# Layer-1 scores of the second query block as three passes over high and low halves, with new issue orders

**Profiler page.** How to read it: one execution, slowest core, us unless ns; L and a number is a source line. 1 busy time by engine, 2 the same in 40 slices (tenths; PEclk the granted TensorE clock), 3 DMA queues, 4 the chain that set the end, 5 groups by cost and what they waited for, 6 DMA issues and landing times.

```text
span 325.6 us, 5196 instructions; the slowest of 8 cores (322.9 to 325.6 us)
## 1 busy us (share of the span) xinstructions
PE 312.5 (96%) x1556; PEld 236.3 (73%) x1556; DVE 235.1 (72%) x672; ACT 163.5 (50%) x395; POOL 168.0 (52%) x181
## 2 busy tenths in 40 slices
PE   8889989999999999999999999999999999999991
PEld 8566976658777667888887676678888767666760
DVE  1798996969699779655573678787446367989973
ACT  3337374454355456667765342546766534325430
POOL 0034575655955458854465560584634545029941
PEclk9999999999999999999999999999999999999997
DMA  2690333491200822210000000486000000046701
GB/s 56 190 355 10 72 107 83 68 266 71 66 1 2 224 71 62 67 32 0 2 1 18 1 0 8 140 199 181 3 0 2 2 0 0 10 122 197 220 13 32
DMA packets 13151, 24.07 MB, mean 74 GB/s; under 512 B 2036, under 2 KB 3444, under 8 KB 12868
## 3 DMA queue, kind: packets, MB, share of 16 engines
q1 hardware_dynamic: 12708, 23.41, 25.5%
q10 hardware_dynamic: 416, 0.33, 0.5%
HBM read 23.05 MB, written 0.69 MB: 73 GB/s over the span
## 4 chain that ended last, share of the span: by engine, by line
PE 76%; DVE 11%; issue 4%; DMA 3%; ACT 2%; POOL 1%; DVEq 1%; POOLq 0%; ACTq 0%
PE bank L320 13%; PE bank L322 12%; PE bank L321 12%; PE bank L755 11%; PE bank L690 4%; PE bank L654 4%; PE bank L678 3%; PE bank L653 2%; PE bank L692 2%; PE bank L518 2%; DMA resid<-in_xT 2%; PE bank L580 2%; DMA raw<-in_w_l 2%; DVE scratch L1198 1%; DVE hid L1170 1%
## 5 line engine op out<-in xcount | busy, mean ns | idle before, releaser
L1456 POOL TENSOR_TENSOR hid<-hid,row_w 128x512 f32<-128x512 f32 x63 | 83.1, 1329 | 52.1 <-DVE hid L1355 34.2
L968 ACT ACTIVATE hid<-bank 128x512 f32<-128x512 f32 x74 | 44.2, 598 | 70.6 <-PE bank L322 48.8
L320 PE MATMUL bank<-x_hi,ffn_hi 128*128 128x512 f32 x148 | 70.0, 473 | 0.3 <-DVE hid L1355 0.3
L1349 DVE SCALAR_TENSOR_TENSOR hid<-hid,bank 128x512 f32<-128x512 f32 x74 | 50.4, 682 | 22.0 <-ACT hid L968 21.7
L322 PE MATMUL bank<-x_hi,ffn_lo 128*128 128x512 f32 x148 | 58.2, 393 | 0.0
L321 PE MATMUL bank<-x_lo,ffn_hi 128*128 128x512 f32 x148 | 58.0, 392 | 0.0
L755 PE MATMUL bank<-hid,ffn_dn 128*128 128x512 f32 x114 | 56.4, 594 | 0.0
L1355 DVE TENSOR_TENSOR hid<-bank,hid 128x512 f32<-128x512 f32 x64 | 44.0, 687 | 3.2 <-PE bank L322 1.8
L1444 POOL TENSOR_TENSOR scratch<-scratch 128x128 f32<-128x128 f32 x64 | 30.8, 507 | 27.9 <-DVE scratch L1331 27.8
L320 PEld LDWEIGHTS bank<-x_hi,ffn_hi 128*128 128x128 f32 x148 | 27.8, 188 | 14.9 <-issue 6.8
L321 PEld LDWEIGHTS bank<-x_lo,ffn_hi 128*128 128x128 f32 x148 | 27.9, 189 | 9.1 <-issue 5.3
(11 more groups left out here) (202 smaller groups left out, 582.5 us busy)
## 6 DMA issues: line engine op xcount, KB each, us to landing
row_w<-cw_dram SPq DMA_DIRECT2D x64, 128.0 KB, 3.4
raw<-in_w_ffn SPq DMA_DIRECT2D x18, 256.0 KB, 2.7
row_w<-cw_dram SPq DMA_DIRECT2D x16, 256.0 KB, 7.2
ffn_dn<-in_w_dn SPq DMA_DIRECT2D x1, 1280.0 KB, 11.0
raw<-in_w_l SPq DMA_DIRECT2D x3, 384.0 KB, 8.4
ffn_dn<-in_w_dn SPq DMA_DIRECT2D x1, 1088.0 KB, 15.3
late_sb<-in_late SPq DMA_DIRECT2D x1, 696.0 KB, 6.1
resid<-in_xT SPq DMA_DIRECT2D x2, 256.0 KB, 5.0
```

Of the source, the lines that this page charges most:

```text
L320: nc.tensor.matmul(out_, w_hi, m_hi, start=start, stop=False, **more)
L968: nc.scalar.activation(hid[:, n % HELD, :], f_bank(n, 0)[:], ACT.Tanh, scale=0.5).then_inc(th_ready, 1)
L1349: nc.vector.scalar_tensor_tensor(out=h, in0=h, scalar=1.0, in1=f_bank(n, 0)[:], op0=ALU.add, op1=ALU.mult).then_inc(s_ready, 1)
L1456: nc.gpsimd.tensor_tensor(h, h, row_w[:, row, :], ALU.mult).then_inc(w_ready, 1)
```

**Old kernel.**

| What | Before |
|---|---|
| Time, median of 3 runs | 326.97 us (326.1 to 327.55) |
| Span of the profiled execution, slowest core | 325.6 us |
| Spans of the 8 cores | 322.9 to 325.6 us |
| TensorE matmuls, busy | 312.5 us (96%), 1,556 instructions |
| VectorE, busy | 235.1 us (72%) |
| ScalarE, busy | 163.5 us (50%) |
| GpSimd, busy | 168.0 us (52%) |
| Chain that ended last, share of TensorE | 76% |
| L653, scores of the first query block | 12.9 us, 64 instructions |
| L654, scores of the second query block | 19.1 us, 64 instructions |

**Computes.**

```python
q = (x @ Wq + bq).reshape(Bsz, Tlen, NUM_HEADS, HEAD_DIM)
kv = x @ Wkv + bkv
k, v = (kv[..., :HEAD_DIM], kv[..., HEAD_DIM:])
...
q = q + pe[None, None, :, :]
k = k + pe[None, :, :]
scores = jnp.einsum('bhqd,bkd->bhqk', q, k) * scale
scores = jnp.where(causal[None, None, :, :], scores, jnp.finfo(scores.dtype).min)
probs = jax.nn.softmax(scores, axis=-1)
attn = jnp.einsum('bhqk,bkd->bhqd', probs, v)
```

**Patch.** The second query block's scores become three passes over halves of the queries and keys. For each group, ScalarE makes a high half of the keys once and of each head's second-block queries (two sequences, 256 columns); VectorE subtracts it to make the low half. The halves lie in `hid_hi` and `hid_lo`: the keys in the first buffer, the queries of two heads in the second. The first query block's scores stay as they were. TensorE waits, at the first sequence of a head, for its low half. The strings of all five engines are laid anew; the new threads are Q and q on ScalarE and H and h on VectorE. Of the strings only those of TensorE and ScalarE are shown.

```diff
--- before.py
+++ after.py
@@ -120,29 +120,29 @@
...
 PE_ORDER = (
     "AAAAABaAAMAaAaAAxAABBBxxxxxxxxBxxxBxBbBBBBbxbyxFFFBFBxFFEFEFyFFFEEyFFFyFFyFFyyyyFyyFFFFyyFFFEEFEFFEy"
-    "FFFyFFEFEEFEyEFFEFFEEEFEEFEFFECFEFFFFEFFCEFFFCFFCFFCFFCCFFFCCFFCCFCCFcCCucCCucCCucCCucCCucCCuCcCCucC"
-    "CEucCEcuCCucCFuCcFCucFFucEucEucFFuFFuEEEFEFFFuEFuEEFFFEFEEEEuFFDFFEFFFFEDFFFEDDDFFFDDDDFFDDFDDFDDdFD"
-    "DdDDdDvDvDdvDvdDDdvDdDDvdDDvDdvDDvDdFDdvDdFvdvEdvEdvFdvFvFFvEEEFEFFFvEFvEEFFFFFFFEEvFFEEEFFNFFFFEFFE"
+    "FFFyFFEFEEFEyEFFEFFEEEFEEFEFFECFEFFFFEFFCFEFFFCCFFCFFFCFCCFCFCFCCFCFCcCCucCCFCcCuCcuCucCECcCuCcCCucu"
+    "CCucCEcCFCCucuFCEcuCFcuFcEucuFcuFuFFuEEEEFFFFuEFuEEFFEEFEFEEuFFFDFFFEFFFDEFEFDDDFFDDDDFFDDFDFDFDDdDD"
+    "FDDdDvDdvDdDvdDDvdvDdDDvdDDvDdvDvDDdFFdDvdDvdEvdvEdvFdvFvFFvEEEFEFFFvEFvEEFFFFFFFEEvFFEEEFFNFFFFEFFE"
     "FEFFFEEFFEFEFFFFFFEEFFFFEEEEEEEEENN"
 )
 ACT_ORDER = (
-    "AAAAABgaaMmXmXCmaBaBBWxWWWWnWbnxWnxWFxFnWWxnFFWbybFFFFHFHFWWFFFHFyFHyFFyHFHyXFFHFHXFWFFWCFFCWFFWCFFW"
-    "CCFFCCWcCcucuCcucuCcucuCcuccucFuFcucuWcuccuuFuFuWFFWuFFuuFFuFFFDFDFFDFDDDDFdFDddvDvddvdDvdvDvdvddvdv"
-    "ddvdvdvdvFvFvvFFvFFvvFFFFvFFFHFNFHFFHFHFHFFHFFHHNN"
+    "AAAAABgaaMmXmXCmaBaBBWxWWWWnWbnxWnxWFxFnWWxnFFWbybFFFFHFHFWWFFFHFyFHyFFyHFHyXFFHFHXFWFFWCFFCFFWCWFQF"
+    "FCCQCCWFcQCcucQWuCccuQCucucQFuCcucQuccuQcucQFWuccuuFcuuFuWFFuFFuuFFuFFFDFFDWDFqqDDFDDFqdDddqvDddvqdv"
+    "DFvdvqDvdvdqvddqvddqvdvvdvdFvFvvFFvFFvvFFFFvFFFHFNFHFFHFHFHFFHFFHHNN"
 )
...
@@ -250,6 +250,14 @@
             (P, GT), (P, 2, GT), (P, TILES, L1_HEADS * P), (P, HELD_P, SC), (P, 2, SC),
             (P, HELD_P, 2), (P, HELD_P, 2), (P, HELD_P, 2))
 
+        k_hi, k_lo = hid_hi[:, 0, :], hid_lo[:, 0, :]
+
+        def second_block(h):
+
+            whole = qT[:, h % 2, :].rearrange("p (s b c) -> p s b c", s=SEQS, b=2)[:, :, 1, :]
+            c = slice(h % 2 * SEQS * P, (h % 2 + 1) * SEQS * P)
+            return whole, *(half_[:, 1, c].rearrange("p (s c) -> p s c", s=SEQS) for half_ in (hid_hi, hid_lo))
+
 
         x_loaded = [sem(f"x_loaded{g}") for g in range(GROUPS)]
         wl0_loaded, early_loaded, late_loaded, l1_loaded = (sem(f"{n}_loaded") for n in ("wl0", "early", "late", "l1"))
@@ -278,6 +286,7 @@
         pe_k_ready = sem("a1_pe_k_ready")
         kT_ready, vhi_ready, vlo_ready, qT_ready = sem("a1_k_ready"), sem("a1_v_hi"), sem("a1_v_lo"), sem("a1_q_ready")
         vwp_ready, vw_ready = sem("a1_vw_psum"), sem("a1_vw_ready")
+        qk_hi_ready, qk_lo_ready = sem("a1_score_hi"), sem("a1_score_lo")
         sc_ready, nm_ready, e_ready = sem("a1_scores_ready"), sem("a1_masked_ready"), sem("a1_exp_ready")
         r_ready, p_ready = sem("a1_recip_ready"), sem("a1_probs_ready")
         tr_ready, pt_ready, pv_done = sem("a1_probsT_psum"), sem("a1_probsT_ready"), sem("a1_values_done")
@@ -651,7 +660,10 @@
                     if U + u:
                         pe.wait_ge(nm_ready, U + u)
                     nc.tensor.matmul(SCORE[:, 0:P], qT[:, h % 2, o:o + P], kT[:, o:o + P], start=True, stop=True)
-                    nc.tensor.matmul(SCORE[:, P:SC], qT[:, h % 2, o + P:o + SEQ], kT[:, o:o + SEQ], start=True, stop=True)\
+                    if q == 0:
+                        pe.wait_ge(qk_lo_ready, (L1_HEADS + 1) * g + h + 2)
+                    _, high, low = second_block(h)
+                    three_pass(SCORE[:, P:SC], high[:, q, :], low[:, q, :], k_hi[:, o:o + SEQ], k_lo[:, o:o + SEQ])\
                         .then_inc(sc_ready, 1)
                     yield
 
@@ -935,6 +947,16 @@
                     copy_vw(t, 1, PROJ)
                     yield
 
+            def a1_high(g):
+                act.wait_ge(kT_ready, g + 1)
+                nc.scalar.activation(k_hi, kT, ACT.Copy).then_inc(qk_hi_ready, 1)
+                yield
+                for h in range(L1_HEADS):
+                    act.wait_ge(qT_ready, L1_HEADS * g + h + 1)
+                    whole, high, _ = second_block(h)
+                    nc.scalar.activation(high, whole, ACT.Copy).then_inc(qk_hi_ready, 1)
+                    yield
+
             def a1_exponents(g):
                 U = UNITS * g
                 for e in range(UNITS):
@@ -1020,7 +1042,7 @@
             in_order(ACT_ORDER, dict(
                 A=a0_first(0), m=a0_copies(0), n=a0_copies(1), g=gate_exps(), a=a0_factors(0), x=a0_heads(0), B=a0_first(1), b=a0_factors(1),
                 y=a0_heads(1), C=a1_projections(0), c=a1_exponents(0), u=a1_turns(0), D=a1_projections(1), d=a1_exponents(1),
-                v=a1_turns(1), F=gates(), W=weights(), N=last_norms(), M=memories_out(), H=high_halves(), X=down_weights()))
+                v=a1_turns(1), Q=a1_high(0), q=a1_high(1), F=gates(), W=weights(), N=last_norms(), M=memories_out(), H=high_halves(), X=down_weights()))
 
 
         @block.vector
@@ -1324,6 +1346,17 @@
                         take_q(u // SEQS + 1, PROJ)
                         yield
 
+            def a1_low(g):
+                n = (L1_HEADS + 1) * g
+                dve.wait_ge(qk_hi_ready, n + 1)
+                nc.vector.tensor_tensor(k_lo, kT, k_hi.bitcast(F32), ALU.subtract).then_inc(qk_lo_ready, 1)
+                yield
+                for h in range(L1_HEADS):
+                    whole, high, low = second_block(h)
+                    dve.wait_ge(qk_hi_ready, n + h + 2)
+                    nc.vector.tensor_tensor(low, whole, high.bitcast(F32), ALU.subtract).then_inc(qk_lo_ready, 1)
+                    yield
+
             def a1_sums(g):
                 U = UNITS * g
                 for e in range(UNITS):
@@ -1407,7 +1440,7 @@
             nc.vector.memset(ones[:].bitcast(F32), 1.0).then_inc(set_up, 1)
             in_order(DVE_ORDER, dict(
                 A=a0_first(0), q=a0_first_q(0), m=a0_first_sums(0), g=gates(), a=a0_factors(0), x=a0_heads(0), B=a0_first(1), r=a0_first_q(1), n=a0_first_sums(1),
-                b=a0_factors(1), y=a0_heads(1), C=a1_scores(0), u=a1_sums(0), D=a1_scores(1), v=a1_sums(1), F=hidden(), L=low_halves(), N=last_norms()))
+                b=a0_factors(1), y=a0_heads(1), C=a1_scores(0), u=a1_sums(0), D=a1_scores(1), v=a1_sums(1), H=a1_low(0), h=a1_low(1), F=hidden(), L=low_halves(), N=last_norms()))
 
 
         @block.gpsimd
```

More of the change, by code:

```diff
@@ L122 @@
 SP_ORDER = (
-    "WWWWWWWWWWSWRRRRRRRRWWWWSRRRRRRRRWWWWWWWSRRRRRRRRRRRRRRRRSRRRRRRRRRRRRRRRRNN"
+    "WWWWWWWWWWSWRRRRRRRRWWWWWWSRRWRRWRWWRWRRSRRRRRRRRRRRRRRRRSRRRRRRRRRRRRRRRRNN"
 )
@@ L138 @@
     "AAAAAAAAqgmmaAamaAAAmBamaaamaBaBBxxrBBxBxBnxBBnBxbnbnbxbxFxFFbFbFbFFbFbFFFyFFyFFLFFFyLyFyFFFFyFFFLFF"
-    "FLFFyFyFyFFLFFLFFFLFLFCFFCFFFFFFFCFFCFFFCFCFFFFFFFCCuCuCCuCuCCuCuCCuCCuCCuCCuuFFCFuCCuCFCuCuuFFFFuuF"
-    "FFFFFFuFuFuFFDFFDFFFFFFFDFFFDDDFFFFDDFvDFFDDvvDDDvDvvDDvDDvDDvDDvvDDDvvDDvDvvFFFFvvFFFFFFFvFvFvFFFFF"
-    "FFFNFNFFFLFFFFFLFFFLFFFLFLFFFFLFFFFFLFFLNNNNNN"
+    "FLFFyFyFyFFLFFLFFFLFLFCFFCFFFFFFFFCFFCFFCFFFFCFHFHCFCCuHCuFCCHuCuCCHuCuCHuCFCuCCHuCuCCHuFCCCuuHFCuFu"
+    "CFFuFFuuFFFFFFFuFuFuFFFDFFFDFFFFFDFFDDDhhFFFFDDFDFvhDDDvvhDvDDvhvDDDhvDvDDhvFDDDhvFvDvDvDhDvDvFvFFFv"
+    "vFFFFFFFvFvFvFFFFFFFFNFNFFFLFFFFFLFFFLFFFLFLFFFFLFFFFFLFFLNNNNNN"
 )
 POOL_ORDER = (
-    "mXmXmWWWWWAWnnnWWnWWnWFFFFFWWFFBFFFFFFXFFFXWCWFWFFWFFWFFWFCCCCCCCCCCCFCCWFCCCFWFCWFFFFDFFFFFFFFFDFDD"
-    "DDDDDDDDDDDDDFFDFFFFFNFFFFFFFFFFFFFFN"
+    "mXmXmWWWWWAWnnnWWnWWnWFFFFFWWFFBFFFFFFXFFFXWCWWFWFFWFCCCCCWCCCCFCCFCWCCCFFCFWFFCFFFFFDFFWFDFDDDDFFDD"
+    "FDDFDDDDDDDFFFDFFFFFFNFFFFFFFFFFFFFFN"
 )
```

**Predicted.** TensorE was taken to bound the kernel in layer 1's attention, busy for all 106 us. From 326.97 us, less 3.2 us saved, plus 0.4 us for waits, came 324.2 us, range 321.8 to 327.4.

**After the run.** Faster: a run takes 0.73% less time than it did.

The kernel with the change took 324.77 us (median of 4 runs, 324.47 to 325.16) beside 327.26 us for the kernel before in the same session: a ratio of 0.9927, 95% interval 0.9910 to 0.9944. It is faster by 0.73%, or 2.4 us. In some executions the cores of one die show a lower granted clock and the kernel takes some per cent longer; such executions are left out of the medians of this document.

A forecast was written before the change was run, and what follows sets the result against it.

The forecast's parts named there:

- That TensorE's stream sets the time: In layer 1's two attention stages TensorE is busy all 106 us, so the end moves by what its stream loses.
- The size of the saving: Second-block scores, 32 units: float32 matmul of 0.43 us becomes three passes of 0.33 us, about 0.10 us a unit, 3.2 us.
- the pass: One 256-column pass of the second block's scores on TensorE: 0.11 us, half of 0.22 us for 512 columns.
- That weight loads keep up with short passes: TensorE's loads keep the 0.11 us pace of 256-column passes, as for transposes: three matmuls with three loads in 0.33 us.
- The allowance of 0.4 us for waits: Added to the time for waits, as the chain before each head's scores has little over for queueing: 0.4 us.
- That the chain of copy and subtraction has just enough time: Between a head's projection and scores, up to 1.1 us of added operations fit into at least 1.6 us of other work.
- The strongest way to the other side: Late copies and subtractions, or passes held to 0.15 us, lose some 0.06 us a unit: 329 us; slower by over 0.5%: 0.09.
- a late chain: Copy and subtraction come late for most heads' scores; one of two alternative causes given for 329 us.
- passes held to 0.15 us by their loads: Weight loads hold TensorE's 256-column passes to 0.15 us; the other alternative cause given for 329 us.
- VectorE's work: Subtractions per group, one 512-wide and eight 256-wide: 1.09 + 8 x 0.55 = 5.5 us, with room in the stage.

**Why the prediction was right, and where its steps were off.**

**The cause.** The kernel became faster because TensorE, full all through layer 1's attention, does the second block's scores in three short passes in place of one float32 matmul. With only that matmul put back, and new orders, copies and subtractions kept, the kernel took 327.1 us, the time of before (ratio 0.9998). Two stretches of TensorE's stream show the same, one with the attention of each group of tokens in it, between instructions that every version of the kernel has. They are given here as medians of the 8 cores. From before to after they fell by 1.26 and 1.16 us, and with the float32 matmul put back they grew by 1.32 and 1.20 us.

**That TensorE's stream sets the time** held. It was busy for 105.9 of 106 us in the two windows of attention after the change, and its total busy time fell by 2.4 us, as much as the run.

**The size of the saving** was forecast as 0.10 us a unit, 3.2 us in all. It is 1.32 and 1.20 us for 16 units each, 0.08 us a unit, 2.5 us in all. The term that was mis-sized is the pass: 0.11 us was taken for 256 columns, by halving the 0.22 us of a pass over 512, and the trace shows 0.12 us from start to start. A float32 matmul of 0.43 us less 0.08 us saved leaves 0.117 us a pass. So the saving fell short by 0.7 us, which is 0.007 us for each of the 96 passes. Two things are in it. The row of 0.22 us was a short one: eight passes over 512 columns of the kernel before, on core 7, take 1.83 us from the first of these lines to the second, 0.229 us each:

```profile
304.62 0.39 PE L320 MATMUL bank<-x_hi,ffn_hi 128*128 128x512 f32 x1
...
306.45 0.40 PE L322 MATMUL bank<-hid_hi,dn_lo 128*128 128x512 f32 x1
```

Half of that is 0.114 us, 0.004 us more than was taken. The other 0.003 us come from halving itself, which also halves what a pass costs beside its columns. When the passes were widened to 320 columns, each grew by just the 0.027 us of 64 columns and took 0.14 to 0.15 us, so about 0.01 us of every pass is no column. The Trainium skill (TensorE: Matmul & The Clock Gate, Back-to-back issue gap) gives an isolated gap of N/2.4 + 2.5 ns. The slope agrees with the run at 320 columns; the constant was about 10 ns here (0.117 us against the 0.107 us of 256 columns), and the measurement decides.

**That weight loads keep up with short passes** was argued from the transposes, three loads and three matmuls in 0.33 us. It held: had loads set the pace at 256 columns, 64 more columns would have been partly free, and they cost their full time. The Trainium skill (TensorE: Matmul & The Clock Gate, LDWEIGHTS) puts a load of 128 columns at 128/1.2, an estimate of 107 ns, as long as the columns of a 256-column pass. The trace does not contradict it: loads of these passes start 0.11 to 0.12 us apart, in records of 0.19 us that overlap, and no run here times a load by itself.

**The allowance of 0.4 us for waits** has no wait for the new halves behind it: no idle time stands before the three passes. In the first stretch almost nothing was lost: the fall of 1.26 us is nearly the whole of the 1.32 us that the form is worth. In the second, the added operations cost 0.4 us: it took 81.10 us with them, the new orders and the float32 matmul, and 80.69 us with the new orders and that matmul alone. The new orders, which the prediction put at nothing, had saved as much there (81.06 to 80.69 us). So the net loss was 0.1 us, and the gain of 2.4 us is that of the form. That the forecast of 324.2 us lies within 0.6 us of the measured 324.77 is in part luck: a saving forecast 0.7 us too large was half made up by the allowance of 0.4 us, of which 0.1 was needed. The other half of the distance is that the kernel before took 327.26 us beside it, and the forecast had started from 326.97.

**That the chain of copy and subtraction has just enough time** was right of the new orders and wrong of the old ones, and the forecast did not tell them apart: it counted what stands between a projection and its scores and took the orders as given. With the same three passes in the old orders, the new operations set in as early as their operands allow, the kernel took 331.0 us. With one VectorE operation of it made three places later it took 327.5 us, just the time of before. The gain therefore needs both: the form supplies 2.5 us, and the new orders keep it from being lost again in waits. That no filling of the old orders would do so is not shown, as these two were the only ones run.

**The strongest way to the other side**, 329 us, named two causes. One was a late chain. In the old orders it led there, though the largest part, about 3.5 us, was an early subtraction that blocked expert tiles, and not a late one that kept the scores waiting. The other was passes held to 0.15 us by their loads. That would be 0.45 us for three against 0.43 us, a loss of 0.02 us a unit and not the 0.06 us of the forecast, and the passes took 0.12 us. How much each single wait takes of the 2.4 us between the old orders with the one operation moved and the new orders (ratios to before of 0.9996 and 0.9927) was not separated.

**VectorE's work** was forecast as 5.5 us a group, by 1.09 us for 512 columns. The keys took 0.68 us and the queries 0.446 us a head, 0.68 + 8 x 0.446 = 4.2 us. The mean of 1.09 us came from subtractions of the expert network between 0.68 and 1.77 us long; most of the new ones are at the low end, with a median of 0.42 us and one of 0.88 us for 256 columns. The Trainium skill (VectorE: DVE Perf Modes, The TRN2 errata) gives (N + 151)/0.96 ns for float32 operations on two tensors; as estimates that is 691 and 424 ns, and the trace agrees with 682 ns and a median of 420.

**What to carry to other kernels.**

On a full TensorE, three passes over halves take less than the float32 matmul that they replace: here 0.35 us in place of 0.43 us at 256 columns. That matmul takes as long as four times 256 columns at 2.4 GHz, the passes three times that and about 0.01 us each. A gain of 0.08 us each pays by count, and only while the halves are made on engines with room. Put the making of the halves where the maker will not have to wait: in a fixed order an operation whose input is late blocks all the ready work behind it, and one such place cost more (about 3.5 us) than 32 cheaper matmuls brought (2.5 us). To price a change of this size, compare between two instructions of the full engine that both kernels share. In the kernels before and after, the first such stretch agreed within 0.1 us on all cores and the second within 0.8 us, while whole spans differed by over 2 us.

**What the runs showed of the hardware that was not expected.**

- With the three passes in the old orders, all eight cores had a single wait of TensorE of 2.1 us in a kernel that otherwise keeps it full. On four of them a granted clock of 0.50, 1.2 GHz, followed, and the stretch took 89.6 us; on the other four the clock did not fall, and it took 87.9 to 88.1 us. The fall cost 1.6 us. What decides between the two is not shown.
- Passes of 256 and 320 columns go at 0.12 and 0.14 to 0.15 us, their columns at 2.4 GHz and about 0.01 us more. A transpose with its own load goes at 0.11 us.
- VectorE's subtraction of 512 columns took 0.68 us in each of its 2 instances on the keys and up to 1.77 us in the expert network, a spread that its mean hides. Its cause is not shown.
